# First expert layer in two row tiles of 64 rows, with a new order of work on every engine

**Profile.** One profiled execution on the slowest core, in us unless ns is written; L12 is line 12 of the kernel. 1 busy time (PEld: TensorE's weight loads), 2 busy tenths in 40 slices (PEclk: granted clock), 3 DMA queues, 4 the chain that ended last, 5 costly groups with the idle time before them and its releaser, 6 DMA issues.

```text
span 120.1 us, 3035 instructions; the slowest of 8 cores (119.2 to 120.1 us)
## 1 busy us (share of the span) xinstructions
PE 106.3 (89%) x1024; PEld 92.9 (77%) x1024; DVE 88.5 (74%) x528; ACT 58.3 (49%) x158; POOL 26.8 (22%) x71
## 2 busy tenths in 40 slices
PE   6787999999796999999999997998799998978950
PEld 6655787766675898889989995996699997978850
DVE  0000082599799799999998999999958999999520
ACT  4000442318365898373387276448429965241400
POOL 8900120118458105120220012222220202200000
PEclk9999999999999999999999999999779999999999
DMA  4999999980000000000000000000000000000000
GB/s 89 247 283 301 314 331 346 325 297 23 3 0 3 8 0 0 3 0 5 0 0 0 8 0 0 0 5 0 3 0 0 0 5 25 3 18 18 27 1 28
DMA packets 1791, 8.17 MB, mean 68 GB/s; under 512 B 168, under 2 KB 752, under 8 KB 1520
## 3 DMA queue, kind: packets, MB, share of 16 engines
q1 hardware_dynamic: 1776, 7.98, 21.3%
HBM read 7.64 MB, written 0.34 MB: 66 GB/s over the span
## 4 chain that ended last, share of the span: by engine, by line
PE 41%; DVE 39%; DMA 8%; issue 5%; ACT 2%; SPq 1%; DVEq 0%
DMA early<-early_dram 8%; PE bank L673 7%; PE bank L824 7%; PE bank L768 7%; DVE ln L1100 4%; DVE h L1279 4%; DVE stats L1088 4%; DVE xn L1123 3%; PE bank L846 3%; PE bank L852 2%; PE bank L813 2%; PE bank L688 2%; PE bank L782 1%; DVE ln L1103 1%; PE bank L871 1%
## 5 line engine op out<-in xcount | busy, mean ns | idle before, releaser
L1088 DVE BATCH_NORM_STATS2 stats<-h 82x6 f32<-82x64 f32 x64 | 9.5, 209 | 17.8 <-ACT h L431 17.7
L358 POOL TENSOR_TENSOR xn<-h,ln 82x256 f32<-82x256 f32 x16 | 9.8, 613 | 56.6 <-DVE ln L1096 56.6
L768 PE MATMUL bank<-xt,moe_pack 128*128 128x164 f32 x112 | 22.0, 324 | 0.0
L673 PE MATMUL bank<-image,w_conv 128*64 128x164 f32 (+1 forms) x208 | 19.8, 332 | 1.3 <-DMA image<-image_dram 1.3
L824 PE MATMUL bank<-moe_pack,h 128*82 128x64 f32 x224 | 19.5, 237 | 0.3 <-DVE h L1279 0.3
L824 PEld LDWEIGHTS bank<-moe_pack,h 128*82 128x82 f32 x224 | 18.2, 153 | 0.7 <-DVE h L1279 0.6
L673 PEld LDWEIGHTS bank<-image,w_conv 128*64 128x64 f32 (+1 forms) x208 | 14.1, 146 | 5.0 <-issue 2.6
L768 PEld LDWEIGHTS bank<-xt,moe_pack 128*128 128x128 f32 x112 | 16.9, 197 | 0.6 <-issue 0.2
L477 ACT ACTIVATE h<-bank,moe_pack 128x328 f32<-128x328 f32 x28 | 14.4, 530 | 5.2 <-PE bank L768 5.0
L1279 DVE TENSOR_TENSOR h<-bank,h 128x328 f32<-128x328 f32 x28 | 13.6, 491 | 1.5 <-PE bank L813 1.4
L436 ACT ACTIVATE xt<-bank 128x164 f32<-128x164 f32 x16 | 4.9, 307 | 10.6 <-PE bank L688 10.5
(11 more groups left out here) (158 smaller groups left out, 214.2 us busy)
## 6 DMA issues: line engine op xcount, KB each, us to landing
image<-image_dram SPq DMA_DIRECT2D x3, 1008.0 KB, 14.2
moe_pack<-moe_dram SPq DMA_DIRECT2D x1, 1231.5 KB, 21.8
moe_pack<-moe_dram SPq DMA_DIRECT2D x1, 1179.0 KB, 20.0
image<-image_dram SPq DMA_DIRECT2D x2, 504.0 KB, 6.2
early<-early_dram SPq DMA_DIRECT2D x1, 603.5 KB, 9.4
out_dram<-result SPq DMA_DIRECT2D x4, 82.0 KB
w_conv<-conv_dram SPq DMA_DIRECT2D x1, 224.0 KB, 2.9
w_conv<-conv_dram SPq DMA_DIRECT2D x1, 192.0 KB, 5.2
```

Source lines behind the costliest of these rows:

```text
L358: pool.tensor_tensor(xn[i % 2][c][:], h[c][:], mean.unsqueeze(2).broadcast_to([L, Q, D]), ALU.subtract).then_inc(centred[i], 1)
L673: mm = pe.matmul(conv_bank[c][s * D:(s + 1) * D, 0:QCOLS], w_conv[rows, t, :], image[c][rows, i, :, s, m:m + L], start=(t == 0), stop=(t = ...
L768: mm = pe.matmul(both_images(hidden_bank(i, n))[:, s, :], W[i]["w1"][:, s, 2 * k:2 * k + 2, :].rearrange("p e h -> p (e h)"), xt[2 * i + 1 ...
L1088: ins = dve.bn_stats(st[:, b, :], h[c][:, b, :])
```

**Starting point.**

| | before |
|---|---|
| median of the timed runs | 124.56 us |
| the profiled execution, its own time | 121.9 us |
| its span on the slowest core | 120.1 us |
| spans of the 8 cores | 119.2 to 120.1 us |
| mean granted TensorE clock, by core | 0.971 to 0.997 |
| TensorE busy | 106.3 us (89%) |
| VectorE busy | 88.5 us (74%) |
| ScalarE busy | 58.3 us (49%) |
| GpSimd busy | 26.8 us (22%) |
| TensorE in the chain that ended last | 41% |
| VectorE in that chain | 39% |
| read from memory | 7.64 MB |

**Computes.**

```python
p = _unfold(x, 64, 25, 64, 12)                     # 128 images, 82 patches each
h = gelu(p @ tok_weight + tok_bias)                # [128, 82, 64]
# relu attention on layernorm(h), added to h
q, k, v = x @ Wq.T, x @ Wk.T, x @ Wv.T
h += (relu(causal(q @ k.T)) / row_counts) @ v @ Wo.T
# experts 0, on layernorm(h): E = 6, the best two, three layers
h1 = relu(einsum('bsd,edh->bseh', x, expert_w1) + expert_b1)
h2 = relu(einsum('bseh,ehf->bsef', h1, expert_w2) + expert_b2)
out = einsum('bsef,efo->bseo', h2, expert_w3) + expert_b3
# softmax attention with rope on layernorm(h), added to h
# experts 1, on layernorm(h): E = 8, the best two, two layers
hid = gelu(tokens @ w1[e] + b1[e]); y = hid @ w2[e] + b2[e]
out = out + combine[:, e:e + 1] * y                # every expert is computed
```

**Modification.** The first layer's weights are stored once in each half of the partitions, without the zero rows. Each product contracts over one half of the partitions (64 rows) and writes a bank of its own; ScalarE reads a pair of neighbouring banks. In expert stage 0 all pairs use banks 0 and 1; in stage 1, from the ninth pair on, banks 0 and 1 take turns with 6 and 7. Beside that, the written-out orders of TensorE, ScalarE, VectorE and GpSimd are all replaced. TensorE now runs all patch products of the first quarter at once and has its 37 warm-up products behind `multiply_first`; the orders of the start are shown, the rest of the lists is left out. The bank of the fourth quarter's patches moves from 0 to 4.

```diff
-    [("w1", (2, E0, D)), ("b1", (NP0,)), ...
+    [("w1", (E0, D)), ("b1", (NP0,)), ...
-    [("w1", (2, E1, D)), ("b1", (NP1,)), ...
+    [("w1", (E1, D)), ("b1", (NP1,)), ...
...
-        conv_bank = [bank(0), bank(1), bank(0), bank(0)]
+        conv_bank = [bank(0), bank(1), bank(0), bank(4)]
...
-        def hidden_bank(i, n):
-
-            return bank(1) if i == 0 and n < SINGLE else bank(n % 2)
+        def hidden_pair(i, n):
+
+            first = 6 if i == 1 and n >= SPLIT and n % 2 else 0
+            return psum[:, first:first + 2, 0:QCOLS]
...
-        SINGLE = 2 * NP0
+        SPLIT = 2 * NP1
...
                 def gelu(c):
+                    if c == 0:
+                        act.wait_ge(early_loaded, 16)
                     act.wait_ge(summed, c + 1)
...
-                        act.activation(h1[c][k][:], both_images(hidden_bank(i, c * NE[i] + k)), (ACT.Relu, ACT.Gelu)[i], bias=W[i]["b1"][:, k:k + 1]).then_inc(h1_ready[i], 1)
+                        act.activation(h1[c][k][:], hidden_pair(i, c * NE[i] + k), (ACT.Relu, ACT.Gelu)[i], bias=W[i]["b1"][:, k:k + 1]).then_inc(h1_ready[i], 1)
...
                 act.wait_ge(blanked, 1)
-                preload(ACT.Gelu)
-                act.wait_ge(early_loaded, 16)
-                place_first()
                 gelu(0)
                 store(0)
+                place_first()
                 place_second()
-                gelu(1)
+                preload(ACT.Gelu)
                 copy_input(0, 0)
-                store(1)
                 ra_copy_q(0)
                 ra_copy_v(0)
+                gelu(1)
+                store(1)
                 gelu(2)
+                store(2)
...
-                        if c >= 2:
-                            pe.wait_ge(stored, c - 1 if c == 2 else c)
+                        if c == 2:
+                            pe.wait_ge(stored, 1)
+                        if c == 3:
+                            pe.wait_ge(w_placed, 2)
...
                         if i == 0 and n == 0:
-                            pe.wait_ge(stored, 2)
-                        elif i == 0 and n == SINGLE:
-                            pe.wait_ge(stored, NQ)
+                            pe.wait_ge(stored, 3)
                         elif i == 1 and n == 0:
                             pe.wait_ge(h1_ready[0], NQ * NP0)
-                        wait(pe, h1_ready[i], n if i == 0 and n < SINGLE else n - 1)
+                        elif i == 1 and n == SPLIT + 1:
+                            pe.wait_ge(added[2], NQ)
+                        wait(pe, h1_ready[i], n if i == 0 or n <= SPLIT else n - 1)
+                        pair = hidden_pair(i, n)
                         for s in (0, 1):
-                            mm = pe.matmul(both_images(hidden_bank(i, n))[:, s, :], W[i]["w1"][:, s, 2 * k:2 * k + 2, :].rearrange("p e h -> p (e h)"), xt[2 * i + 1][c][:],
+                            rows = slice(s * D, (s + 1) * D)
+                            mm = pe.matmul(pair[:, s, :], W[i]["w1"][rows, 2 * k:2 * k + 2, :].rearrange("p e h -> p (e h)"), xt[2 * i + 1][c][rows],
                                            start=True, stop=True)
                         mm.then_inc(h1_done[i], 1)
...
-                    if i == 0:
-                        pe.wait_ge(w_placed, 2)
-                    elif c == 0:
+                    if i == 0 and c == 0:
+                        pe.wait_ge(stored, NQ)
+                    elif i == 1 and c == 0:
                         pe.wait_ge(added[1], NQ)
...
+                taps(0, 0, 13)
+                turn_patches(0)
+                multiply_first()
                 warm_up()
-                taps(0, 0, 9)
-                multiply_first()
-                taps(0, 9, NTAP)
                 multiply_second()
-                turn_patches(0)
-                taps(1, 0, NTAP)
+                taps(1, 0, 3)
                 ra_turn(0)
-                taps(2, 0, 3)
+                taps(1, 3, 7)
+                ra_value(0)
+                taps(1, 7, 9)
+                ra_query(0)
+                taps(1, 9, 11)
+                taps(2, 0, 2)
...
-        "w1": apart(I["L0_ffn_expert_w1"].transpose(1, 0, 2)), "b1": by_pair(I["L0_ffn_expert_b1"]),
+        "w1": twice(I["L0_ffn_expert_w1"].transpose(1, 0, 2)), "b1": by_pair(I["L0_ffn_expert_b1"]),
...
-        "w1": apart(I["L1_ffn_w1"].transpose(1, 0, 2)), "b1": by_pair(I["L1_ffn_b1"]), "wr": block_diagonal([I["L1_ffn_router_w"].T] * 2),
+        "w1": twice(I["L1_ffn_w1"].transpose(1, 0, 2)), "b1": by_pair(I["L1_ffn_b1"]), "wr": block_diagonal([I["L1_ffn_router_w"].T] * 2),
```

More of the change, by code:

```diff
@@ L92 @@
 PACK_MOE = [
-    [("w1", (2, E0, D)), ("b1", (NP0,)), ("wr", (2 * RH,)), ("br1", (1,)), ("wr2", (4 * EP,)), ("br2", (E0,)), ("first", (E0,)),
+    [("w1", (E0, D)), ("b1", (NP0,)), ("wr", (2 * RH,)), ("br1", (1,)), ("wr2", (4 * EP,)), ("br2", (E0,)), ("first", (E0,)),
      ("w2", (NP0, 128)), ("b2", (NP0,)), ("wo", (NP0, D)), ("bo", (128,)), ("part", (3,)), ("sel", (2, NP0, 128))],
-    [("w1", (2, E1, D)), ("b1", (NP1,)), ("wr", (2 * EP,)), ("first", (E1,)), ("wo", (NP1, D)), ("bo", (128,)), ("part", (3,)), ("sel", (2, NP1, 128))],
+    [("w1", (E1, D)), ("b1", (NP1,)), ("wr", (2 * EP,)), ("first", (E1,)), ("wo", (NP1, D)), ("bo", (128,)), ("part", (3,)), ("sel", (2, NP1, 128))],
 ]
@@ L545, in _ @@
                 hidden1(0, 0, 2, 3)
-                exponents(1)
-                gelu(3)
                 hidden2(0, 1, 2)
-                hidden1(0, 1, 0, 1)
-                store(3)
+                round_sel(0)
                 hidden2(0, 2, 3)
                 copy_combine(0, 0)
-                hidden1(0, 1, 1, 2)
[L554 to L559, removed]
+                copy_input(1, 1)
+                router_hidden(1)
+                hidden1(0, 1, 0, 1)
+                copy_input(0, 3)
+                exponents(1)
+                hidden1(0, 1, 1, 2)
                 ra_copy_q(3)
                 ra_copy_v(3)
+                hidden1(0, 1, 2, 3)
+                weight_of_second(0, 1)
+                copy_input(1, 2)
+                hidden2(1, 0, 1)
+                hidden1(0, 2, 0, 1)
                 router_hidden(2)
-                hidden2(1, 2, 3)
+                hidden2(1, 1, 3)
+                copy_input(2, 0)
+                exponents(2)
+                hidden1(0, 2, 1, 2)
                 copy_combine(0, 1)
[L565 to L568, removed]
+                round_sel(1)
+                copy_qk(0)
                 weight_of_second(0, 2)
-                copy_qk(0)
+                hidden1(0, 2, 2, 3)
+                copy_input(1, 3)
+                raise_(0)
+                router_hidden(3)
                 hidden2(2, 0, 1)
[L572 to L575, removed]
                 sa_copy_v(0)
-                hidden2(2, 2, 3)
+                copy_p(0)
+                hidden2(2, 1, 3)
                 exponents(3)
                 copy_combine(0, 2)
-                copy_p(0)
                 copy_input(2, 1)
+                copy_qk(1)
                 weight_of_second(0, 3)
-                hidden1(0, 3, 0, 1)
-                copy_qk(1)
-                hidden1(0, 3, 1, 3)
+                hidden1(0, 3, 0, 2)
                 raise_(1)
@@ L612, in _ @@
                 copy_p(3)
-                hidden1(1, 1, 2, 4)
-                hidden1(1, 2, 0, 1)
[L615 to L619, removed]
+                hidden1(1, 1, 1, 2)
+                copy_combine(1, 1)
+                hidden1(1, 1, 2, 3)
+                weight_of_second(1, 2)
+                hidden1(1, 1, 3, 4)
+                copy_input(3, 3)
+                hidden1(1, 2, 0, 1)
+                copy_combine(1, 2)
+                hidden1(1, 2, 1, 3)
+                weight_of_second(1, 3)
                 hidden1(1, 2, 3, 4)
-                copy_combine(1, 2)
-                weight_of_second(1, 3)
-                hidden1(1, 3, 0, 2)
+                hidden1(1, 3, 0, 1)
                 copy_combine(1, 3)
-                hidden1(1, 3, 2, 4)
+                hidden1(1, 3, 1, 4)
             @block.tensor
@@ new lines, in _ @@
+                taps(3, 0, 1)
+                ra_mix(0)
+                taps(2, 5, 6)
+                taps(3, 1, 2)
+                taps(2, 6, 7)
+                taps(3, 2, 3)
+                taps(2, 7, 10)
+                taps(3, 3, 4)
+                taps(2, 10, 12)
+                taps(3, 4, 5)
+                taps(2, 12, 13)
+                taps(3, 5, 8)
+                turn_patches(2)
+                taps(3, 8, 10)
+                turn_experts(1, 0)
+                taps(3, 10, 11)
@@ L931, in _ @@
[L931 to L938, removed]
+                layer2(0, 1, 2)
+                layer1(0, 0, 2, 3)
+                ra_score(2)
+                layer2(0, 2, 3)
+                ra_mix(2)
+                turn_combine(0, 0)
+                turn_experts(1, 1)
@@ L939, in _ @@
+                spread(0, 0, 0, 1)
+                router(1)
```

(139 more changed lines are left out.)

376 lines of the change are left out of this document (151 added, 225 removed).

**Estimate beforehand.** The prediction took VectorE and TensorE to bound the kernel in turn, with TensorE leading the tail. Its terms, -2.0 -2.0 -1.5 +0.5, summed to -5.0 us, giving 119.5 us, range 116.3 to 122.8.

**After the run.** The edit cost 9.2% of the run time.

| | before | after |
|---|---|---|
| median | 124.78 us (10 runs, 121.76 to 126.74) | 134.21 us (11 runs, 132.69 to 135.17) |
| ratio of the times | | 1.092, 95% interval 1.084 to 1.100 |
| the profiled execution | 121.9 us | 135.41 us |
| its spans by core | 119.2 to 120.1 us | 124.3 to 133.6 us |
| mean granted TensorE clock by core | 0.971 to 0.997 | 0.910 to 0.950 |

What follows compares the result with a forecast made beforehand.

Steps and rivals of the forecast that it cites:

- the start: Start of the kernel: first quarter's products all at once, 2.0 us, and first attention woven into second quarter's products, 1.5 us.
- The row halves: First layer's 28 pairs of products: halves overlap, saving 4 to 6 us of TensorE time, some 2 us on the path.
- The warm-up: Behind the first weight products: 4.1 us, hidden before, partly falls into the wait for the second image; charged 0.5 us.
- The strongest way to the other side: Halves run serially, warm-up costs 4 us, first layer waits for ScalarE: about 126 us; slower by over 2% 0.05.
- That VectorE bounds the middle: From 48 to 60 us VectorE is busy 11.90 us of 12, so TensorE savings there lie off the path.

**Why the prediction was wrong.**

I forecast 119.5 us with 77% for faster; the kernel took 134.2 us for 124.8, a ratio of 1.092.

The step that failed is the largest term of my sum, the start: that running all products of the first quarter at once (2.0 us) and weaving the first attention into the second quarter's (1.5 us) would bring VectorE forward by 3.5 us. It was read from when things could start, not from what each engine would wait for in its fixed order. The main cause of the slowdown is in the new orders: with full-height products and with warm-up and table load back at the front they still took 129.3 us against 123.3, 6.0 of the 9.4 us (by the ratios 5.4 of 9.2 per cent), and giving each pair a bank of its own in turns left that at 129.1.

With the warm-up at the front the first quarter did move: its transposes begin at 13.6 us for 15.2, as the mean of the cores. VectorE gained nothing by it. The new order puts 52 records of patch products between the transposes and the scores of the first attention, where the old one had 20, and transposes the second quarter's patches behind these scores instead of ahead of them. So VectorE waits 6.9 us for the scores on six cores of the changed kernel and about 8.5 us on two, where it waited 1.0 us on all; and in every kernel with the new orders it waits 6.5 us or more. It has 10.5 us of work done at 36 us instead of 14.6 (11.0 with full-height products). Since it is busy 46 of 48 us from there to 84 us, this is not recovered: with the new orders alone, on core 0, the last result of the first expert stage is 5.2 us later and the tail adds 1.8.

The clock at the start is not needed for that loss. With full-height products and the warm-up in its new place seven cores keep a granted clock of 1.00 from 14 to 24 us, and VectorE has the same 11.0 us done. With the warm-up at the front it falls below that on all eight (0.66 to 0.83 over the stretch), after waits of TensorE of 0.6 to 1.8 us for the first activation, 0.9 us for the weights that ScalarE places and up to 0.7 us for the first layer norm, and the wait for the scores grows to 8.0 to 9.5 us. How the loss divides between single moves of the orders is open: no run moved the scores alone. Taking the old first step back into the new orders did not help (131.3 us; there the transposes of the first attention, behind 12 records of patch products where the old order had 52, held TensorE up for 2.75 us). The new first step alone in the old kernel cost 1.5 us by the medians and nearly 5 against the two shortest runs before.

The row halves: I took a pair from 0.60 to 0.36 us, by the patch products' pairs, and counted a gain of some 2 us on the path. A pair came to 0.48 us in the chain, so the 28 pairs give 3.4 us at full clock instead of 4 to 6. (The busy time of the group fell by 5.8 us, from 22.0 to 16.2, but part of that lies under other work.) "TensorEngine Tiling (Array Packing)" of the Trainium skill, under Theoretical Speedup, has up to 2 times for a contraction of 64 rows; the trace shows 0.60 to 0.48 us, 1.25 times. What I left out altogether is that shorter work on an engine that waits often can lower its clock. With half-height products and the old start the kernel took 133.7 us, with full-height ones and nothing else changed 129.3: the cheaper products cost 4.4 us net. The mean granted clock went from 0.96 to 0.91, and in the tail from 104 to 118 us from 1.00 on all cores to 0.55 to 0.64 on five. Those five took 21.8 to 23.2 us from the first to the last result of the last stage, the three that kept 1.00 took 17.5, and full-height products take 18.7. Issuing every half product twice brought all cores back to 1.00 there (133.4 us, the doubled work eating the gain), which points to the lighter load and not to the form of the products. In the old orders the same exchange cost 8 us (137.1 to 145.1). "TensorE: Matmul & The Clock Gate" of the Trainium skill, Part 1, says that "the default state is throttled, and activity releases the throttle"; the trace agrees, as the two runs with more work on TensorE have the higher clock (0.96 and 0.95 for 0.91).

The warm-up: I charged 0.5 us for its new place and took no account of the table load, though both had moved. What they cost is not settled. Taking both back won 2.3 us by the medians with full-height products (131.6 to 129.3), but one of the four runs before it had taken 129.2; with half-height ones it won 0.5 us. The warm-up takes 2.2 us of TensorE on most cores in its new place, and on these cores the clock stays full behind it. So the parts do not add up: what is won at one place is partly lost again by the clock at another.

The strongest way to the other side that I named was that the halves run one after the other, the warm-up costs 4 us and the single pair of banks makes the first layer wait, for 126 us. The halves do overlap in part (0.48 us for 0.60), and in the new orders the single pair of banks costs nothing that can be measured. In the old ones it costs 12.7 us, so the halves can't be had without either that loss or new orders, and the new orders are where the most was lost.

That VectorE bounds the middle fits the traces (46 of 48 us busy). It makes a saving on TensorE worth little there, and it also keeps losses: what VectorE misses before 36 us is still missing at the end.

**What to carry to other kernels.**

Before work is brought forward on an engine that takes it in order, look at what the next engine will wait for. Here the first attention's scores came to stand behind 52 records of other work instead of 20, and the next quarter's input behind them, and VectorE stood for 6.9 us instead of 1.0. Check as well that there is enough ready work ahead of each result that TensorE itself waits for. Price a saving on TensorE at the clock it leaves: where the engine waits several times in a few microseconds, making its products shorter can cost more by the granted clock than it saves. When a cheaper form needs twice the banks, count the orders that have to change for it as part of its cost.

**What the runs showed of the hardware.**

- The clock fell after short waits, and with more work between them it did not. On core 3 with half-height products and the old start TensorE stood still for 0.86 and 0.44 us between 104 and 105.7 us, and from 106 us ran at 1.2 GHz. With every half product issued twice it stood for 0.58 and 0.44 us at the same place and stayed at 2.4 GHz; the same orders with full-height products stayed there from 104 to 118 us on every core. In the old orders, where half-height products also wait for ScalarE, one core stayed at the lower clock for 40 us, from 92 to 132, with TensorE busy 30.0 us of the 36 from 84 to 120.
- At 1.2 GHz the busy time hides the clock: a window shows the engine as full (11.86 us of 14) while 83 records pass instead of 133. The count of records beside the busy time gives it away.
- At the very start the pace and the granted clock in the rows do not agree. Without the warm-up 28 records of patch products took 4.39 us on core 6 of the kernel after, 157 ns each, under a clock shown as 1.00; behind the warm-up 28 took 2.47 us on core 3 of the kernel before, 88 ns each. There go by the time of a record.
